# Experts' products as three one-pass products, with weight parts prepared in the token stage

### What is the reference?

```python
# token stage, one of L = 4 layers
xp = x @ W_in_l.T
x_in, x_gate = jnp.split(xp, 2, axis=-1)
u = _silu(conv(x_in) + cb)                     # 4 taps
hs = scan(h = 0.95 * h + 0.05 * (u @ WB.T))
y = (hs @ WC.T + Dv * u) * _silu(x_gate)
x = layernorm(y @ Wo.T + x) * g + b
...
# expert stage: T = 2048 tokens, D = 256, H = 704, E = 8
scores = softmax(xt @ Wg.T)
w, idx = top_k(scores, 2)                      # w normalised, cw holds it by expert
h = silu(einsum('td,ehd->teh', xt, W1)) * einsum('td,ehd->teh', xt, W3)
out = einsum('teh,edh->ted', h, W2)
y = einsum('te,ted->td', cw, out)
```

### What was edited?

The experts' weights come in one array of 16 halves of 128 x 2176 (W1, W3 and W2 of half an expert's columns each). In each step of the token stage one half is loaded into one buffer (`split`); ScalarE copies it to float32r (`high`), GpSimd subtracts that from it in place (the low part), and the queue of SyncE stores both parts to DRAM and loads the next half. The expert stage loads both parts of an expert (4.5 MB) into a ring of four, and reloads a place when its expert's last downward product is done. The rows and the hidden rows get a high part by ScalarE and a low part by VectorE, and each product becomes three one-pass products. One bank instead of two of the next tile's upward products now stands ahead of the turning of the hidden rows.

```diff
@@ token_stage, SyncE
+            def load_expert(l, s, n):
+                at(sp, e_stored, n * 32)
+                sp.dma_start(split[:, :], a["s5_w"][l, s]).then_inc(e_loaded, 16)
+            def store_expert(l, s, n):
+                at(sp, e_high, n + 1)
+                sp.dma_start(parts[l, s, 0], high[:, :].bitcast(F32)).then_inc(e_stored, 16)
+                at(sp, e_low, n + 1)
+                sp.dma_start(parts[l, s, 1], split[:, :]).then_inc(e_stored, 16)
+            def weights(l, s):
...
+            load_expert(0, 0, 0)
+            for s in range(1, B):
+                store_expert(0, s - 1, s - 1)
+                load_expert(0, s, s)
             with sp.Fori(1, L) as l:
...
+                for s in range(B):
+                    weights(l, s)
+                    store_expert(l - 1 if s == 0 else l, (s - 1) % B, l * B + s - 1)
+                    load_expert(l, s, l * B + s)
+            store_expert(L - 1, B - 1, L * B - 1)
+            at(sp, e_stored, L * B * 32)
@@ token_stage, ScalarE
                         silu_u(m - 1)
                 silu_u(MI - 1)
+                at(act, e_loaded, n * 16 + 16)
+                at(act, e_stored, n * 32)
+                act.activation(high[:, :], split[:, :], ACT.Copy).then_inc(e_high, 1)
@@ token_stage, GpSimd
                 if mid:
-
+                    at(pool, e_high, n)
+                    pool.tensor_tensor(split[:, :].bitcast(F32R), split[:, :], high[:, :], ALU.subtract).then_inc(e_low, 1)
                     at(pool, o_psum, 2 * n - 4)
                     gate(n - 1, s + 1, (0, 1))
@@ expert_stage
-        w13, w2 = sb("w13", [P, E, KD, 2 * F]), sb("w2", [P, E, len(FC), D])
+        RING, W13, WALL = 4, KD * 2 * F, KD * 2 * F + len(FC) * D
+        w = sb("w", [P, RING, 2, WALL], F32R)
@@ expert_stage, SyncE
             for e in range(E):
...
+                if e >= RING:
+                    if e == RING:
+                        sp.wait_ge(table_ready, 3)
+                    sp.wait_ge(y_psum, sp.value_load(endi[0:1, e - RING:e - RING + 1], min_val=1, max_val=NT))
+                need(sp, w_loaded, 32 * e)
+                for i in range(2):
+                    sp.dma_start(halves(e, i).bitcast(F32), parts[e // 2, 2 * (e % 2):2 * (e % 2) + 2, i].rearrange("q p c -> p q c")).then_inc(w_loaded, 16)
@@ expert_stage, TensorE
-                        mm = pe.matmul(bank[bk][:, 0:c1 - c0], xT[:, i % 3, k, :], w13[:, bass.ds(expert[i], 1), k, c0:c1].rearrange("p o c -> p (o c)"), start=(k == 0), stop=(k == KD - 1))
+                        mm = split_product(pe, bank[bk][:, 0:c1 - c0], x_parts(i, k), w_parts(i, slice(0, P), k * 2 * F + c0, k * 2 * F + c1), k == 0, k == KD - 1)
...
-                    mm = pe.matmul(bank[6][:, 0:D], hT[0:w, c, :], w2[0:w, bass.ds(expert[i], 1), c, :].rearrange("p o c -> p (o c)"), start=(c == 0), stop=(c == len(FC) - 1))
+                    mm = split_product(pe, bank[6][:, 0:D], (hT[0:n, 0, c, :], hT[0:n, 1, c, :]), w_parts(i, slice(0, n), W13 + c * D, W13 + (c + 1) * D), c == 0, c == len(FC) - 1)
...
                 if i + 1 < NT:
-                    up(i + 1, (0, 1))
+                    up(i + 1, (0,))
                 turn_hidden(i)
                 if i + 1 < NT:
-                    up(i + 1, (2,))
+                    up(i + 1, (1, 2))
@@ expert_stage, VectorE
+            def low_x(i):
+                dve.wait_ge(x_high, i + 1)
+                dve.tensor_tensor(xT[:, i % 3, 1, :, :], bank[3][:, 0:D].rearrange("p (k t) -> p k t", k=KD), xT[:, i % 3, 0, :, :], ALU.subtract).then_inc(x_ready, 1)
+            def low_h(i):
+                dve.wait_ge(hT_high, 2 * i + 1)
+                dve.tensor_tensor(hT[:, 1, 0:4, :].rearrange("p c t -> p (c t)"), bank[4][:, :], hT[:, 0, 0:4, :].rearrange("p c t -> p (c t)"), ALU.subtract)
...
```

More of the change, by code:

```diff
@@ L70, in token_stage @@
         rows_gathered, embedded = [sem(f"rows_gathered{b}") for b in range(B)], [sem(f"embedded{b}") for b in range(B)]
+        parts, split, high = K["expert_parts"], sb("expert_low", [P, K["expert_parts"].shape[-1]]), sb("expert_high", [P, K["expert_parts"].shape[-1]], F32R)
+        e_loaded, e_high, e_low, e_stored = sem("e_loaded"), sem("e_high"), sem("e_low"), sem("e_stored")
         w_in_loaded, w_b_loaded, w_c_loaded, w_out_loaded, ln_loaded, par_loaded = (
@@ L101, in _ @@
                   w_c_scaled, xT_psum, y_psum, bu_psum, veps, stats, p_tap, p_conv1, p_conv2, rstd_ready, xg_ready, var,
-                  w_c_split, hs_made, hs_high, w_in_split, xT_high, taps_set, d_set)
+                  w_c_split, hs_made, hs_high, w_in_split, xT_high, taps_set, d_set, e_high, e_low, e_stored, e_loaded)
             sp.dma_start(idx[:, :], a["x"]).then_inc(ids_loaded, 16)
@@ L111, in _ @@
             sp.dma_start(ln_b[:, :], a["tok_ln_b"][0].broadcast_to([P, D])).then_inc(ln_loaded, 16)
-            with sp.Fori(1, L) as l:
[L114 to L124, removed]
+            def load_expert(l, s, n):
+                at(sp, e_stored, n * 32)
+                sp.dma_start(split[:, :], a["s5_w"][l, s]).then_inc(e_loaded, 16)
@@ new lines, in store_expert @@
+            def store_expert(l, s, n):
[4 more added lines that the diff above has]
+            def weights(l, s):
+                if s == 0:
+                    at(sp, w_in_split, l * 2)
+                    sp.dma_start(w_in[:, :, :], a["W_inT"][l]).then_inc(w_in_loaded, 16)
+                    at(sp, w_c_scaled, l)
+                    sp.dma_start(w_c[:, :], a["W_CT"][l]).then_inc(w_c_loaded, 16)
+                    at(sp, bu_psum, l * B)
+                    sp.dma_start(w_b[:, :, :], a["W_BT"][l]).then_inc(w_b_loaded, 16)
+                if s == 1:
+                    at(sp, o_psum, l * (2 * B))
+                    sp.dma_start(w_out[:, :, :], a["W_outT"][l]).then_inc(w_out_loaded, 16)
+                if s == 2:
+                    at(sp, x_ready, l * B)
+                    sp.dma_start(ln_g[:, :], a["tok_ln_g"][l].broadcast_to([P, D])).then_inc(ln_loaded, 16)
+                    sp.dma_start(ln_b[:, :], a["tok_ln_b"][l].broadcast_to([P, D])).then_inc(ln_loaded, 16)
@@ L2101, in expert_stage @@
         cnt, cnti, tiles, ends, jump = sb("cnt", [P, E]), sb("cnti", [P, E], I32), sb("tiles", [P, E]), sb("ends", [P, E]), sb("jump", [P, E])
[L2102 to L2106, removed]
+        tef, texp, wrapf, ring, endi, xrowf, xrowp, xrow = sb("tef", [1, NT]), sb("texp", [1, NT], I32), sb("wrapf", [1, NT]), sb("ring", [1, NT], I32), sb("endi", [1, E], I32), sb("xrowf", [P, NT]), sb("xrowp", [P, 2, NT]), sb("xrow", [P, NT], I32)
+        xt, xT = sb("xt", [P, XR, XW]), sb("xT", [P, 3, 2, KD, P], F32R)
+        s1, hh, hT, yt = sb("s1", [P, F]), sb("hh", [P, 2, F]), sb("hT", [P, 2, len(FC), P], F32R), sb("yt", [P, YR, D])
+        w_loaded, x_high, hT_high = sem("w_loaded"), sem("x_high"), sem("hT_high")
         loaded, out_started = sem("loaded"), sem("out_started")
@@ L2120, in _ @@
             sp.dma_start(out[TOK:TOK + P, :], h[:, B, 0, :]).then_inc(out_started, 16)
+            parts = K["expert_parts"]
+            halves = lambda e, i: w[:, e % RING, i, :].rearrange("p (q c) -> p q c", q=2)
             for e in range(E):
-                sp.dma_start(w13[:, e, :, :], a["s5_w13"][e]).then_inc(w_loaded[e], 16)
-                sp.dma_start(w2[:, e, 0:5, :], a["s5_w2"][e, 0:5 * P].rearrange("(c p) d -> p c d", p=P)).then_inc(w_loaded[e], 16)
-                sp.dma_start(w2[0:F - 5 * P, e, 5, :], a["s5_w2"][e, 5 * P:F]).then_inc(w_loaded[e], 16)
+                if e >= RING:
[5 more added lines that the diff above has]
+                    sp.dma_start(halves(e, i).bitcast(F32), parts[e // 2, 2 * (e % 2):2 * (e % 2) + 2, i].rearrange("q p c -> p q c")).then_inc(w_loaded, 16)
             sp.wait_ge(out_started, 16 * (B + 1))
@@ L2141, in turn @@
                 mm.then_inc(x_psum, 1)
-            expert = {}
+            slot = {}
+            x_parts = lambda i, k: (xT[:, i % 3, 0, k, :], xT[:, i % 3, 1, k, :])
+            w_parts = lambda i, rows, c0, c1: [w[rows, bass.ds(slot[i], 1), j, c0:c1].rearrange("p o c -> p (o c)") for j in range(2)]
             def up(i, parts):
                 if 0 in parts:
-                    expert[i] = pe.value_load(texp[0:1, i:i + 1], min_val=0, max_val=E - 1)
-                    if i < E:
-                        pe.wait_ge(w_loaded[i], 48)
+                    slot[i] = pe.value_load(ring[0:1, i:i + 1], min_val=0, max_val=RING - 1)
+                    pe.wait_ge(w_loaded, pe.value_load(texp[0:1, i:i + 1], min_val=32, max_val=32 * E))
                     need(pe, x_ready, i + 1)
@@ L2160, in turn_hidden @@
                 need(pe, hT_ready, i)
-                for c, (c0, w) in enumerate(FC):
-                    mm = pe.transpose(bank[4 + c // 4][0:w, (c % 4) * P:(c % 4 + 1) * P], hh[:, i % 3, c0:c0 + w], ident[:, :])
+                for c, (c0, n) in enumerate(FC):
```

(48 more changed lines are left out.)

### What does the profiler show before the change?

How to read it: one execution, slowest core, us unless ns; L and a number is a source line. 1 busy time by engine, 2 the same in 40 slices (tenths; PEclk the granted TensorE clock), 3 DMA queues, 4 the chain that set the end, 5 groups by cost and what they waited for, 6 DMA issues and landing times. The chain is left out here.

```text
span 1989.8 us, 23062 instructions
## 1 busy us (share of the span) xinstructions
PE 1606.3 (81%) x7538; PEld 1127.0 (57%) x7538; DVE 1115.7 (56%) x1967; ACT 783.5 (39%) x1337; POOL 623.8 (31%) x562
## 2 busy tenths in 40 slices
PE   6999999995586787877766865768888719999997
PEld 4767676763465666656655521546656515566664
DVE  5788887874589888988974411444434331111111
ACT  4333433321688688697851310122112112222221
POOL 5222222221356656557761100000020322323232
PEclk9999999997699898998997977879999959999999
DMA  3001010001000000000007099029100193121211
GB/s 120 1 4 40 3 40 3 16 0 34 0 1 1 1 1 1 1 1 1 1 2 279 28 344 388 36 76 310 42 22 1 40 336 117 30 32 30 32 32 19
DMA packets 54799, 122.84 MB, mean 62 GB/s; under 512 B 8896, under 2 KB 41536, under 8 KB 46688
## 3 DMA queue, kind: packets, MB, share of 16 engines
q1 hardware_dynamic: 44896, 104.86, 15.3%
q0 software_dynamic: 9792, 16.60, 4.1%
HBM read 91.91 MB, written 29.53 MB: 61 GB/s over the span
## 5 line engine op out<-in xcount | busy, mean ns | idle before, releaser
L883 DVE TENSOR_TENSOR_SCAN s_hs<-s_dA,bank 128x512 f32<-128x512 f32 x256 | 299.9, 1202 | 3.9 <-PE bank L600 1.9
L611 PE MATMUL bank<-ident,s_hs 128*128 128x128 f32 x1024 | 170.8, 294 | 60.5 <-DVE s_hs L883 50.4
L600 PE MATMUL bank<-ident,s_w 128*128 128x128 f32 x1024 | 171.4, 295 | 47.4 <-DVE s_hs L883 34.1
L2155 PE MATMUL bank<-s_w,s_xT 128*128 x468 | 203.5, 571 | 1.7 <-DVE s_hh L2268 1.3
L1000 POOL TENSOR_TENSOR s_w<-s_dtxT,s_bc 128x512 f32<-128x512 f32 x128 | 133.0, 1041 | 164.7 <-PE bank L600 160.1
L742 ACT ACTIVATE s_dA<-s_dt,s_neg_a 128x512 f32<-128x512 f32 x256 | 174.3, 713 | 17.1 <-DVE s_hs L883 17.0
L611 PEld LDWEIGHTS bank<-ident,s_hs 128*128 128x128 f32 x1024 | 126.8, 150 | 83.9 <-DVE s_hs L883 65.1
L600 PEld LDWEIGHTS bank<-ident,s_w 128*128 128x128 f32 x1024 | 129.5, 152 | 78.1 <-DVE s_hs L883 41.1
L39 PE MATMUL bank<-xT,w_in_high 128*128 128x512 f32 x512 | 165.1, 399 | 2.0 <-DVE xT L294 2.0
L1009 POOL TENSOR_TENSOR s_y<-s_y,s_part 128x512 f32<-128x512 f32 x120 | 154.1, 1284 | 11.7 <-ACT s_part L754 11.7
L359 DVE SCALAR_TENSOR_TENSOR acc<-bank,taps,acc 128x511 f32<-128x511 f32 (+2 forms) x192 | 143.1, 746 | 24.9 <-ACT acc L248 20.4
(11 more groups left out here) (342 smaller groups left out, 2900.4 us busy)
## 6 DMA issues: line engine op xcount, KB each, us to landing
s_W<-in_s_W SPq DMA_DIRECT2D x32, 1024.0 KB, 19.5
expert_rows<-s_pad SPq DMA_DIRECT2D x8, 2193.0 KB, 22.2
s_Wg<-in_s_Wg SPq DMA_DIRECT2D x16, 1024.0 KB, 20.9
s_w<-in_s_w SPq DMA_DIRECT2D x8, 1408.0 KB, 14.0
s_w<-in_s_w SPq DMA_DIRECT2D x8, 640.0 KB, 15.4
w_in<-in_W_inT SPq DMA_DIRECT2D x4, 1024.0 KB, 6.9
w_out<-in_W_outT SPq DMA_DIRECT2D x4, 512.0 KB, 3.6
s_w_in<-in_s_in SPq DMA_DIRECT2D x2, 1024.0 KB, 5.0
```

The lines of the kernel that those rows point to most:

```text
L600: mm = pe.transpose(bank[DB[c]][:, t * P:(t + 1) * P], w[:, g % 2, t, c * P:(c + 1) * P], ident[:, :])
L611: mm = pe.transpose(bank[HB[t % 2]][:, c * P:(c + 1) * P], hs[:, g % 2, c, t * P:(t + 1) * P], ident[:, :])
L883: dve.tensor_tensor_scan(hs[:, g % 2, c, :], dA[:, (g * MI + c) % AHEAD, :], bank[DB[c]][:, :], 0.0, ALU.mult, ALU.add).then_inc(hs_ready, 1)
L2155: mm = pe.matmul(bank[bk][:, 0:c1 - c0], xT[:, i % 3, k, :], w13[:, bass.ds(expert[i], 1), k, c0:c1].rearrange("p o c -> p (o c)"), start= ...
```

### How fast was the old version?

| what | before |
|---|---|
| median of three runs | 1992.93 us (1991.06 to 1996.14) |
| the profiled execution | 1991.59 us, span 1989.8 us |
| TensorE busy, granted clock | 1606.3 us (81%), 0.915 |
| VectorE, ScalarE, GpSimd busy | 1115.7, 783.5, 623.8 us |
| 0 to 440 us (token stage): PE, DVE, ACT, POOL busy | 408.2, 338.1, 165.3, 124.9 us, clock 0.99 |
| token stage: input products, first to last start (16 steps) | 19.9 to 428.3 us |
| 1600 to 1990 us (experts): PE, DVE, ACT, POOL busy | 345.8, 69.8, 79.1, 107.9 us, clock 0.93 |
| experts: the chain's steady tile | 8.58 us (1658.09, 1666.67, 1675.25 us ...) |
| DMA, 0 to 440 us and 1590 to 1990 us | 11.22 MB and 31.43 MB |

### What was expected?

TensorE was taken to pace the expert stage, and the one-buffer chain ahead of the xT copy to lengthen token-stage steps. From 1993 us, plus 138, minus 60, it forecast 2071 us, between 2030 and 2115, with slower at 0.90.

### Did it help?

Run time went up by 3.3%.

The kernel after takes 2058.24 us (2055.01 to 2062.74) against 1993.94 us, the median of four runs of the kernel before: 64 us slower. The recorded ratio is 1.0331, 95% interval 1.0305 to 1.0358 (the quotient of the two medians is 1.032). The profiled execution took 2055.01 us, span 2053.0 us.

What follows compares the result with a forecast made beforehand.

Steps and rivals of the forecast that it cites:

- The expert stage would gain 60 us: Expert stage, paced by TensorE at 8.58 us a tile: about 60 us saved over 39 tiles, less if shorter passes feed slower.
- Both product terms: Expert stage, per tile: upward products lose about 1.0 us; eighteen 256-column passes at an estimated 0.125 us save 0.55 us.
- A chain of one buffer would hold the xT copy back by 9.4 us a step: Token stage: subtraction, store, load and ScalarE's copy move the next xT copy from 244.3 to 253.7 us, 9.4 us a step.
- the 18.9 us forecast: Token-stage step, 1/std at 234.8 us to xT copy at 253.7: subtraction 5.4, store and load 11, copy 2.1, waits 0.4 us.
- The copy's 2.1 us: Token stage, ScalarE's copy of the half: 2.1 us, taken from the xT copy's rate.
- The copy stands ahead of the xT copy: Token stage, ScalarE: the 2.1 us copy stands in front of the xT copy, which came 0.27 us after ScalarE fell idle.
- Fourteen steps would grow by 9.4 us each, and the rest by 6: Token stage: fourteen steps give about 132 us; the first steps and the later w_in loads add about 6.
- The strongest way to the other side: Token stage: stores and loads hide in ScalarE's idle time, only 2 us copies show (30 us), 1963 us; faster given 0.08.

### Why was the prediction right?

The main cause of the 64 us: the halves of the experts' weights pass through one buffer in the token stage, so that in each step GpSimd's subtraction, the store of the low part, the next load and ScalarE's copy form one chain ahead of the xT copy, ScalarE's copy of the next step's input. The token stage grew by 114.9 us, and a second buffer alone, with all the work kept, took 82.7 us of that away; the expert stage's gain of about 50 us pays less than half of it.

- **The expert stage would gain 60 us.** It gained less: 51.7 us from the end of the token stage to the end in the two profiles, 47 us in the run with its change alone (1943.5 us). Both product terms are mis-sized. A 256-column pass takes 2.56 us / 18 = 0.142 us, not the 0.125 us that had been estimated; the downward products went from 2.88 to 2.56 us, a saving of 0.32 us where 0.55 us had been taken. The upward ones went from 4.83 to 4.03 us, a saving of 0.80 where 1.0 us had been taken. Turning rows, at nothing in the sum, went from 0.86 to 0.71 us a tile. The Trainium skill, "TensorE: Matmul & The Clock Gate", section "Back-to-back issue gap", says that in a real stream of weight loads and products both set the spacing. The trace leaves room for that and doesn't show it: weight loads are on the engine for 210 of 240 us in the expert stage's steady part (in the run with the expert stage's change alone). What holds a short pass was not tried.
- **A chain of one buffer would hold the xT copy back by 9.4 us a step.** The chain is there as told: 4.90 us of subtraction, 4.15 us from the store's issue to the load's, 5.0 us of load, 2.02 us of copy. From the end of 1/std to the xT copy it took 16.1 us instead of the 18.9 us forecast, mostly because store and load took 9.2 us together where 11 had been taken. (The copy's 2.1 us came out, at 2.02 us, though the xT copy's rate of 1.08 us for 1024 columns would give 2.3.) A second buffer alone, with all the work kept, took the token stage's end from 580.3 to 497.5 us; that shows the chain, and not the work, as the cause of this part.
- **The copy stands ahead of the xT copy.** So it does: with two buffers 32.1 us of growth were left, about 1.7 us in a step inside a layer, and with the copy moved behind the xT copy the stage ended 30.1 us earlier (497.5 to 467.4 us; the kernel 1944.8 us). About 12 of these 30.1 us are steps at a layer's boundary, which came out shorter than in the kernel before for another reason: the split of the input weights on VectorE no longer ran beside GpSimd's gate (2.53 instead of 4.56 us).
- **Fourteen steps would grow by 9.4 us each, and the rest by 6.** Thirteen steps grew, by 8.0 us on average, 104.5 us in all; the first step added 6.3 and the last 4.1 us.
- **What the sum left out.** TensorE, idle for 6.5 to 8.8 us ahead of the output products in 14 of the 16 steps, comes back at 1.2 GHz of its 2.4 GHz: the granted clock is 0.50 to 0.64 over their first 4.1 us in the five steps read, and they took 142.7 us in the stage instead of 122.3. With TensorE kept busy by products that nobody reads, they took 123.0 us and the kernel 2042.2 us. The Trainium skill, "TensorE: Matmul & The Clock Gate", section "HAM oscillation — how this bites in real kernels", tells the same of loops that wait for data: the products after the wait run at the lower rate; this trace agrees. The last two 1/std of the stage stand 23.0 us apart instead of 18.9, and about 23.2 us in both kernels with two buffers; GpSimd's subtraction of 4.8 us runs ahead of its gate there. That is added work that no arrangement tried here hides, and it was not tried by itself.

So a step inside a layer grew by 8.3 us (26.1 to 34.4 us): 2.8 us less than forecast in the chain, and 1.5 to 2 us more behind it by the clock. The mechanism was right; that the total, 2058 us against 2071 us, came closer than its terms did is in part luck: the token stage grew by 115 instead of 138 us, the rest shrank by 52 instead of 60 us, and these two errors go opposite ways, as those of chain and clock do within a step.

The strongest way to the other side was that stores and loads hide and only the 2 us copies show (1963 us). The kernel with two buffers does this, and takes 1980 us; with one buffer the loads did not hide, and ScalarE waited 69.0 us in all for them.

### What carries over to other kernels?

Work that is free by an engine's busy share is not free in an in-order list: follow the ring of its buffer round once (every engine and transfer that must be done with it before it can be filled again), and add up every station between two visits of the engine that also carries the critical work. Where the ring holds up the step, a second buffer takes it apart (82.7 us here; faster transfers were not tried); and the engine's part of the ring belongs where that engine waits for something later, not ahead of the work that the others wait for. Here the same work cost 115 us, 32 us and 2 us in three arrangements; the last figure is 12.4 us lost at the stage's two ends less 10.4 us won at the layers' boundaries, so a sum near zero did not mean that the work was free.

### What did the runs show of the hardware?

In this kernel an idle stretch of TensorE cost twice: 8.7 us of waiting were followed by products at a granted clock of 0.50 (7.05 us by 0.63), 1.5 to 2 us more in a step inside a layer, 19.7 us in the stage. The kernel before has it too at a layer's boundary (clock 0.59 from 221.8 to 226.0 us, 8.86 us for the 32 products, behind 2.71 us of wait). The 72 MB more of DMA traffic (194.8 instead of 122.8 MB), at up to 414 GB/s, left no mark on the output products: they took 116.9 us in the token stage of the run with two buffers and the copy moved, which moves all of it.

GpSimd's subtraction did leave a mark on VectorE in the first step. Beside it, a VectorE copy of 128x4 is recorded at 3.30 us; the same copy took 0.16 us in the kernel before. The two lines of the kernel after, then the one of the kernel before:

```profile
39.27 4.85 POOL L441 TENSOR_TENSOR expert_low<-expert_low,expert_high 128x2176 fp32r<-128x2176 f32 x1 [5.22 <-ACT expert_high L286]
40.85 3.30 DVE L332 COPY d_vec<-par 128x4 f32<-128x4 f32 x1
```

```profile
37.37 0.16 DVE L302 COPY d_vec<-par 128x4 f32<-128x4 f32 x1
```

In the run with two buffers and the copy moved, it is a VectorE subtraction of 64x512 that is recorded at 3.98 us beside GpSimd's, where it took 0.69 us before.
